# The one-hot mask product over 8 partitions in bf16 instead of 128 in float32r

## The chip, the cores and the metric

One core of a Trainium2 chip runs the kernel. The metric is the device time of one execution in microseconds, the median of three runs.

## The reference

Two transformer-like layers work on 16 sequences of 256 tokens with 128 channels. Layer 0 has windowed sigmoid attention and then a block with full attention over the 16 rows that share a position and a mixture of 8 experts; layer 1 is a selective state-space block and a gated network with ternary weights. The change concerns the experts alone:

```
logits = flat @ router_w.T + router_b
probs = softmax(logits)
_, top_i = top_k(probs, 2)
assign = max(top_i, axis=-1)
out = zeros_like(flat)
for e in range(8):
    he = gelu(flat @ w1[e].T + b1[e])
    oe = he @ w2[e].T + b2[e]
    out = where((assign == e)[:, None], oe, out)
return layernorm(h + out)
```

Every token has one expert, `assign`. All eight are computed for every token.

## The kernel before

The work is cut into 16 tiles of 256 tokens. The kernel is written engine by engine, with semaphores set by hand, and goes through three phases: `step_a` (layer 0's first half, until about 131 us), `step_b` (its second half, with the experts) and `step_c` (layer 1, from about 445 us). Within each, a loop over n runs one pass for each tile, and a pass mixes pieces of several tiles: in `step_b` the experts of tile n, the projection and norms of tiles n+1 to n+3, the attention scores of tile n+4 and the input of tile n+5. For n = -6 to -1 only the parts of later tiles run (`filling`, `late_filling`); from n = 11 on parts fall away one by one as the tiles run out, and at n = 13 to 15 `fill` puts first pieces of layer 1 in their place. The order of each engine's instructions is that of the code.

How an expert is chosen: DVE makes a one-hot `hot` of `assign` (tokens on partitions). TensorE transposes it into PSUM, 8 partitions by 256 tokens (L1946), and ScalarE copies that into the first 8 partitions of `hotT` (L791, and L754 for the first tile; semaphore b_hotT). The other 120 partitions of `hotT` are zero, set once by POOL (L476). `up(n, q, e)` (L1784) multiplies the matrix `negsel[:, e, :]`, in whose first 8 partitions row e is 0 and the others are -1e12, by `hotT` (L1789): every channel of a token gets 0 where its expert is e, and -1e12 otherwise. Onto that it adds the product of the expert's first weights with the tokens, in three parts (L1716, L1717, L1718 in `product`), for which weights and tokens were split into a high and a low float32r part. ScalarE's gelu (L738) turns the masked tokens into zero. `down(n, e)` (L1792, products at L1796) multiplies `he` by the expert's second weights, in plain fp32, and accumulates over the experts in bank ACC. One fp32 product appears as two instructions in the profile, so a `down` is four. The bias of the second weights is added by a product of `hotT` with `b_e2` (L1899, in fp32, four instructions), which starts the accumulation.

TensorE's order in a pass (`step_b`, L1868): `up` 0, `up` 1, the output projection of tile n+2 (L1735), the scores of tile n+4 (`scores`: L1807 and 64 instructions L1729, which use a quarter of the array's rows each), the bias product (L1899), `up` 2, `down` 0, `down` 1, `up` 3, a turn (transposes, L1711) of `t_xn`, `down` 2, `up` 4, `down` 3, the turn of `t_h`, `up` 5, `down` 4, the router product (L1926), the projection of tile n+5 (nine float32r products at L1716 to L1718), the transposes of `hot` (L1946), `up` 6, `down` 5, `up` 7, the messages (L1820, 64 instructions that use a quarter of the array's columns each, after waiting for b_hotT), `down` 6, `down` 7, the turn of `t_ctx`. `up` e waits for gelu e-2, `down` e for gelu e. There are two buffers `he`, so gelu e waits for `down` e-2 as well. ScalarE loads a function table each time that it changes between exp and gelu.

Constants come in by DMA during `step_a`: group "b" of the loads (L325) holds `c_negsel`, into `stage_negsel`, and DVE casts it to `negsel` at n = 8 of `step_a` (L1137).

Of the kernel before, what the change touches and what calls it, by code (L numbers as in the profile page):

```python
# [5 lines left out]
F32 = mybir.dt.float32  # L6
BF16 = mybir.dt.bfloat16
F32R = mybir.dt.float32r
U32 = mybir.dt.uint32
ALU = mybir.AluOpType  # L10
ACT = mybir.ActivationFunctionType
AX = mybir.AxisListType

P = 128
D = 128
NB, NT = 16, 256
# [6 lines left out]
NE = 8  # L23
# [5 lines left out]
NEG = -1e12  # L29
ATT_SCALE = float(HD) ** -0.5  # L30
LANES = (0, 1)
# [113 lines left out]
def build(nc, a, out):  # L145
    with ExitStack() as ctx:
        def sb(name, shape, dt=F32):
            return ctx.enter_context(nc.sbuf_tensor(name, shape, dt))

        def sem(name):  # L150
            return ctx.enter_context(nc.semaphore(name))

        ps = ctx.enter_context(nc.psum_tensor("ps", [P, 8, 512], F32))
# [42 lines left out]
        fill_done, cast_ready, expA_ready, zero_ready = (sem(n) for n in (  # L196
            "fill_done", "cast_ready", "expA_ready", "zero_ready"))
# [4 lines left out]
        def vec(name, c=0):  # L202
            return pp[:, PP[name][1] + c:PP[name][1] + c + 1]

        def tok(name, k=2):
            return [sb(f"{name}{l}", [P, k, D]) for l in LANES]
# [7 lines left out]
        def flat3(t):  # L214
# [5 lines left out]
        hTh, hTl = ([sb(f"{n}{k}", [P, NT], F32R) for k in range(4)] for n in ("hTh", "hTl"))  # L220
        w_e2 = sb("w_e2", [P, NE, D])
        rows = sb("rows", [P, 7, D])
        he = [sb(f"he{c}", [P, NT]) for c in range(2)]
        t_h = [sb(f"t_h{k}", [P, 2, D]) for k in range(4)]
        t_yo, t_on, t_z, t_o = (tok("t_" + n) for n in ("yo", "on", "z", "o"))
        hotT = [sb(f"hotT{l}", [P, NT], F32R) for l in LANES]


        x = sb("x", [P, 2 * NB, D])
# [5 lines left out]
        band = sb("band", [P, NBLK * SPAN], BF16)  # L235
        same = sb("same", [P, NBLK * BLK], BF16)
        stage_f = [sb("stage_rep", [P, P]), sb("stage_band", [P, NBLK * SPAN]), sb("stage_same", [P, NBLK * BLK]),
                   sb("stage_negsel", [P, NE, P])]
        t_xn, t_y, t_zn, t_ctx = (tok("t_" + n) for n in ("xn", "y", "zn", "ctx"))
        t_xb = [sb(f"t_xb{k}", [P, 2, D]) for k in range(4)]  # L240

# [17 lines left out]
        hT = chan("hT")  # L259


        negsel = sb("negsel", [P, NE, P], F32R)
        b_e2 = sb("b_e2", [P, D])
        w_router = sb("w_router", [P, NE])
        router_b = sb("router_b", [P, 2, NE])
        iota = sb("iota", [P, NE])
# [75 lines left out]
        S = {n: sem(n) for n in SEMS}  # L342
# [6 lines left out]
        LATE, HE, ACC = 4, 5, 7  # L349
# [35 lines left out]
        def qkv(n):  # L385

            return HE if n < -1 else 0
# [79 lines left out]
        def _(pool):  # L467
# [4 lines left out]
            pool.memset(minus[:, :], -1.0).then_inc(fill_done, 1)  # L472
            pool.memset(eps1[:, :], 1.0 + EPS).then_inc(fill_done, 1)
            pool.memset(eps2[:, :], EPS * EPS).then_inc(fill_done, 1)
            for l in LANES:
                pool.memset(hotT[l][:, :].bitcast(F32), 0.0).then_inc(fill_done, 1)  # L476
            pool.wait_ge(fill_done, 8)
            pool.wait_ge(w_loaded["a"], W_ALL["a"])

            def scale_shift(l, n, ready, src, tmp, dst, g, b, done):  # L480
# [195 lines left out]
        def _(act):  # L676
# [17 lines left out]
            def transposed(l, b, n, t_ps, done):  # L694

                act.wait_ge(t_ps, n)
                act.activation(xh[l][:, :], ps[:, b, 0:NT], ACT.Copy).then_inc(done, 1)
# [43 lines left out]
            def late_filling(n, q, have):  # L741
                l, o = q % 2, 1 - q % 2
                act.wait_ge(S["b_sm"], n + 4)
                act.activation(ex[o][:, :, :], sm[o][:, :, :], ACT.Exp, scale=ATT_SCALE).then_inc(S["b_ex"], 1)
                if have(1):
                    act.wait_ge(S["b_lg"], n + 2)
                    act.activation(le[o][:, :, :], lg[o][:, :, :], ACT.Exp).then_inc(S["b_le"], 1)
                transposed(o, ACC, n + 6, S["b_t_ps"], S["b_xh"])
                act.wait_ge(S["b_qk_ps"], n + 6)
                act.activation(mov[o][:, :], ps[:, HE, NT:2 * NT], ACT.Identity, bias=vec("bk")).then_inc(S["b_kT"], 1)  # L750
                four_heads(o, HE, S["b_hbd"], bqm)
                if have(1):
                    act.wait_ge(S["b_hott_ps"], n + 2)
                    act.activation(hotT[o][0:NE, :], ps[0:NE, LATE, 0:NT], ACT.Copy).then_inc(S["b_hotT"], 1)  # L754
                act.wait_ge(S["b_ht_ps"], n + 3)
                act.activation(hT[l][:, :], ps[:, LATE, 0:NT], ACT.Copy)
                act.activation(hTh[(q + 2) % 4][:, :], ps[:, LATE, 0:NT], ACT.Copy).then_inc(S["b_hT"], 1)
                act.wait_ge(S["b_ctxt_ps"], n + 4)
                act.activation(msgT[o][:, :], ps[:, HE + 1, 0:NT], ACT.Identity, bias=vec("bv")).then_inc(S["b_msgT"], 1)

            def step_b(n, q, have):
                if n in (-2, -1):
                    late_filling(n, q, have)
                    return
                l, o = q % 2, 1 - q % 2
                if have(0):
                    gelu(n, l, 0)
                    gelu(n, l, 1)
                if have(3):
                    act.wait_ge(S["b_sm"], n + 4)  # L770
                    act.activation(ex[o][:, :, :], sm[o][:, :, :], ACT.Exp, scale=ATT_SCALE).then_inc(S["b_ex"], 1)
                if have(1):
                    act.wait_ge(S["b_lg"], n + 2)
                    act.activation(le[o][:, :, :], lg[o][:, :, :], ACT.Exp).then_inc(S["b_le"], 1)
                if have(0):
                    gelu(n, l, 2)
                    gelu(n, l, 3)
                if have(5):
                    transposed(o, LATE, n + 6, S["b_t_ps"], S["b_xh"])
                fill(n, 0)  # L780
                if have(0):
                    gelu(n, l, 4)
                if have(2):
                    act.wait_ge(S["b_ht_ps"], n + 3)
                    act.activation(hT[l][:, :], ps[:, LATE, 0:NT], ACT.Copy)
                    act.activation(hTh[(q + 2) % 4][:, :], ps[:, LATE, 0:NT], ACT.Copy).then_inc(S["b_hT"], 1)
                if have(0):
                    gelu(n, l, 5)
                if have(1):
                    act.wait_ge(S["b_hott_ps"], n + 2)  # L790
                    act.activation(hotT[o][0:NE, :], ps[0:NE, LATE, 0:NT], ACT.Copy).then_inc(S["b_hotT"], 1)  # L791
                if have(5):
                    act.wait_ge(S["b_qk_ps"], n + 6)
                    act.activation(mov[o][:, :], ps[:, qkv(n) + 1, 0:NT], ACT.Identity, bias=vec("bk")).then_inc(S["b_kT"], 1)
                if have(0):
                    gelu(n, l, 6)
                    gelu(n, l, 7)
                if have(5):
                    four_heads(o, qkv(n), S["b_hbd"], bqm)
                if have(3):  # L800

                    act.wait_ge(S["b_ctxt_ps"], n + 4)
                    act.activation(msgT[o][:, :], ps[:, LATE, 0:NT], ACT.Identity, bias=vec("bv")
                                   ).then_inc(S["b_msgT"], 1)
# [254 lines left out]
            for n in range(-6, NB + 1):  # L1059
                step_b(n, n % 4, within(n))  # L1060
                fill(n, 1)
# [641 lines left out]
        def _(pe):  # L1703
# [80 lines left out]
            def up(n, q, e):  # L1784

                if e >= 2:
                    pe.wait_ge(he_ready, n * NE + (e - 1))
                bk = ps[:, HE + e % 2, 0:NT]
                pe.matmul(bk, negsel[:, e, :], hotT[q % 2][:, :], start=True, stop=True, skip_group_check=True)  # L1789
                product(bk, we_h[:, e, :], we_l[:, e, :], hTh[q][:, :], hTl[q][:, :], False).then_inc(he_ps, 1)  # L1790

            def down(n, e):  # L1792
# [75 lines left out]
            def step_b(n, q, have):  # L1868
                l, o = q % 2, 1 - q % 2
# [24 lines left out]
                if have(0):  # L1894

                    if have(-1):
                        pe.wait_ge(b_sum_read, n)
                    for c in range(2):
                        pe.matmul(ps[:, ACC, P * c:P * c + P], hotT[l][:, P * c:P * c + P].bitcast(F32), b_e2[:, :],  # L1899
                                  start=(c == 0), stop=True, skip_group_check=True)  # L1900
                    up(n, q, 2)
                    down(n, 0)
                    down(n, 1)
                    up(n, q, 3)
# [368 lines left out]
            for n in range(-6, NB + 1):  # L2273
                step_b(n, n % 4, within(n))
# [8 lines left out]
def lay_out(inp):  # L2283

    import numpy as np
    f = np.float32
    v = {k: np.asarray(t) for k, t in inp.items()}
    p = np.arange(P)
    r = {"x": v["L0_attn_x"]}
# [7 lines left out]
    r["w_router"] = v["L0_ffn_router_w"].T  # L2297
    r["w_e1"] = v["L0_ffn_w1"].transpose(2, 0, 1)
    r["w_e2"] = v["L0_ffn_w2"].transpose(2, 0, 1)
    r["b_e2"] = np.concatenate([v["L0_ffn_b2"], np.zeros((P - NE, D), f)], 0)  # L2300
    r["rows"] = np.broadcast_to(np.stack([v[n] for n in (
        "L0_attn_gamma", "L0_attn_beta", "L0_ffn_out_b", "L0_ffn_ln1_g", "L0_ffn_ln1_b", "L0_ffn_ln2_g",
        "L0_ffn_ln2_b")])[None], (P, 7, D))
# [29 lines left out]
    own = (p % BLK)[:, None] // NB == np.arange(BLK)[None, :] // NB  # L2333
    r["c_same"] = np.tile(np.where(own, 0.0, NEG).astype(f), (1, NBLK))
    e = np.arange(NE)
    r["c_negsel"] = np.zeros((P, NE, P), f)
    r["c_negsel"][0:NE] = np.where(e[:, None, None] == e[None, :, None], 0.0, NEG)
    r["c_iota"] = np.broadcast_to(e.astype(f), (P, NE))
    r["c_bmask"] = (p[:, None] // CH == np.arange(16)[None, :]).astype(f)
    t = np.arange(NT)[None, :]  # L2340
# [19 lines left out]
```

## Time and profile before

| | |
|---|---|
| runs | 912.69, 912.71, 902.07 us; median 912.69 |
| profiled execution | 912.69 us; span of its instructions 910.9 us |
| mean granted clock of TensorE | 0.917 of full |
| busy: TensorE / DVE / ScalarE / POOL | 782.0 / 655.5 / 586.7 / 441.0 us |
| passes n = 0 to 15 of `step_b` | 197.2 to about 445 us |
| L1789, the product that is changed | 128 instructions |

The time of an execution is its span and 1.8 us around it. PE is TensorE's products and PEld its weight loads, which run ahead of the products; ACT is ScalarE. A product's recorded duration is its latency: in a row of products the starts lie closer together than that. The arrays' shapes stand as rows*columns of the array and then partitions x columns of the moving operand. "f32" stands for both fp32 and float32r.

### The profile page before, as it was taken

Reading aid. Unit: us, or ns where it says so; the run is one execution under the profiler, and the core shown is the slowest. Engines: PE = TensorE matmul, PEld = TensorE weight load, DVE = VectorE, ACT = ScalarE, POOL = GpSimd, SP = SyncE. Lnnn points to the kernel's source line nnn. Section 1 sums busy time; section 2 is a strip of 40 time slices with the busy share of each in tenths; the row PEclk is TensorE's granted clock in tenths of the full one; section 3 lists DMA queues with packets and bytes.
Section 4 is the critical chain, followed back from the end, with each engine's and each line's share of the span. In section 5 each row is a group of like instructions: output and inputs, shape, how many; then the busy total and the mean of one; then the engine's idle time right before and its main releaser. Section 6 shows DMA issues by size and latency. Waiting matters only on the chain.

```text
span 910.9 us, 21586 instructions
## 1 busy us (share of the span) xinstructions
PE 782.0 (86%) x8256; PEld 661.9 (73%) x8256; DVE 655.5 (72%) x1974; ACT 586.7 (64%) x1118; POOL 441.0 (48%) x776
## 2 busy tenths in 40 slices
PE   4978863899999999878768679999999999989996
PEld 4877752789989898867546457777778777767885
DVE  3587763777999999763699958686776867775532
ACT  4586861356767676746787569595867949555641
POOL 2477664233656565455588735436353533434101
PEclk9997985559999999999786889999999999999998
DMA  8400001200000000000000000000000000000000
GB/s 271 146 26 20 21 19 51 56 1 2 3 2 3 2 3 2 2 2 1 1 1 0 1 1 1 1 1 13 1 13 1 2 11 1 13 0 12 13 1 24
DMA packets 22406, 16.95 MB, mean 19 GB/s; under 512 B 2848, under 2 KB 20640, under 8 KB 22048
## 3 DMA queue, kind: packets, MB, share of 16 engines
q1 hardware_dynamic: 21296, 14.95, 5.4%
q8 instruction: 66, 1.08, 0.5%
q10 hardware_dynamic: 1008, 0.63, 0.3%
q14 instruction: 36, 0.29, 0.1%
HBM read 11.38 MB, written 4.19 MB: 17 GB/s over the span
## 4 chain that ended last, share of the span: by engine, by line
PE 56%; DVE 20%; ACT 9%; POOL 8%; issue 6%; DMA 1%; ACTq 0%; POOLq 0%; SPq 0%; DVEq 0%
PE ps L1716 9%; PE ps L1718 8%; PE ps L1717 8%; PE ps L1729 7%; PE ps L1796 6%; PE ps L2161 3%; DVE wall L1375 3%; PE ps L1735 2%; PE ps L1711 2%; PE ps L2020 2%; ACT tau L706 1%; ACT hbd L688 1%; PE ps L1789 1%; PE ps L2074 1%; PE ps L1820 1%
## 5 line engine op out<-in xcount | busy, mean ns | idle before, releaser
L1716 PE MATMUL ps<-h_h,wh_h 128*128 128x512 f32 x256 | 106.2, 415 | 1.4 <-DVE raw L1514 1.2
L1718 PE MATMUL ps<-h_l,wh_h 128*128 128x512 f32 x256 | 101.0, 395 | 0.0
L1717 PE MATMUL ps<-h_h,wh_l 128*128 128x512 f32 x256 | 100.8, 394 | 0.0
L1796 PE MATMUL ps<-w_e,he 128*128 128x128 f32 x512 | 78.2, 286 | 12.7 <-ACT he L738 12.3
L1796 PEld LDWEIGHTS ps<-w_e,he 128*128 128x128 f32 x512 | 67.0, 196 | 17.4 <-ACT he L738 16.9
L1729 PEld LDWEIGHTS ps<-mov,hbd 32*128 32x128 f32 x2048 | 77.7, 230 | 1.3 <-issue 1.3
L1729 PE MATMUL ps<-mov,hbd 32*128 32x32 f32 (+1 forms) x2048 | 76.8, 306 | 1.0 <-issue 1.0
L584 POOL TENSOR_TENSOR term<-term 128x224 f32<-128x224 f32 (+2 forms) x48 | 37.9, 790 | 79.0 <-DVE term L1406 76.5
L738 ACT ACTIVATE he<-ps,pp 128x256 f32<-128x256 f32 x128 | 58.6, 472 | 21.2 <-PE ps L1718 19.7
L1514 DVE SCALAR_TENSOR_TENSOR raw<-ps,pp,gate 128x512 f32<-128x512 f32 x32 | 23.8, 749 | 49.5 <-ACT gate L921 49.3
L1375 DVE TENSOR_TENSOR wall<-dec,wall 128x224 f32<-128x224 f32 (+6 forms) x112 | 48.7, 435 | 14.6 <-ACT dec L876 11.3
L1716 PEld LDWEIGHTS ps<-h_h,wh_h 128*128 128x128 f32 x256 | 48.5, 190 | 14.1 <-issue 2.7
L1718 PEld LDWEIGHTS ps<-h_l,wh_h 128*128 128x128 f32 x256 | 48.5, 189 | 10.8
L1717 PEld LDWEIGHTS ps<-h_h,wh_l 128*128 128x128 f32 x256 | 48.7, 190 | 9.2
L117 POOL TENSOR_TENSOR b_ln_ve<-b_ln_mv,eps 128x2 f32<-128x2 f32 x64 | 12.9, 202 | 79.9 <-DVE b_ln_mv L111 79.9
L1789 PE MATMUL ps<-hotT,negsel 128*128 128x256 f32 x128 | 46.5, 363 | 2.5 <-ACT he L738 2.5
L118 POOL TENSOR_TENSOR b_ln_rs<-b_ln_ve,half 128x2 f32<-128x2 f32 x64 | 46.0, 718 | 5.0
L706 ACT ACTIVATE tau<-ps 128x768 f32<-128x768 f32 x32 | 24.2, 809 | 27.2 <-PE ps L1729 27.2
L946 ACT ACTIVATE hid<-ps,pp 128x512 f32<-128x512 f32 x20 | 13.6, 687 | 39.2 <-PE ps L1718 39.2
L118 POOL TENSOR_TENSOR a_ln_rs<-a_ln_ve,half 128x2 f32<-128x2 f32 x48 | 35.5, 739 | 3.8
L921 ACT ACTIVATE gate<-ps,pp 128x512 f32<-128x512 f32 x32 | 21.8, 686 | 23.7 <-PE ps L1718 23.6
L1717 PE MATMUL ps<-hTh,we_l 128*128 128x256 f32 x128 | 36.9, 288 | 0.0
(299 smaller groups left out, 2522.8 us busy)
## 6 DMA issues: line engine op xcount, KB each, us to landing
x<-in_x SPq DMA_DIRECT2D x16, 128.0 KB
w_h<-in_w_h SPq DMA_DIRECT2D x2, 1024.0 KB, 8.0
x<-x SPq DMA_DIRECT2D x16, 128.0 KB, 1.8
xB<-x SPq DMA_DIRECT2D x32, 64.0 KB
out_x<-xB SPq DMA_DIRECT2D x32, 64.0 KB
w_m<-in_w_m SPq DMA_DIRECT2D x3, 256.0 KB, 3.5
stage_negsel<-in_c_negsel SPq DMA_DIRECT2D x1, 512.0 KB, 4.9
xB<-in_w_e SPq DMA_DIRECT2D x1, 512.0 KB, 6.0
```

The lines of the kernel that those rows point to most:

```text
L118: pool.tensor_tensor(self.rs[l][:, :], self.ve[l][:, :], half[:, 0:self.k], ALU.pow).then_inc(self.rstd_ready, 1)
L584: chain.link(pool.tensor_tensor(y[:, :, j:CH], y[:, :, j:CH], wide[:, HALF - 1 - j, :, j:CH], ALU.add))
L706: act.activation(tau[l][:, 2 * k:2 * k + 2, :], ps[:, 4 * l + 2 * k:4 * l + 2 * k + 2, 0:NBLK * SPAN], ACT.Sigmoid, scale=ATT_SCALE).then_ ...
L738: act.activation(he[e % 2][:, :], ps[:, HE + e % 2, 0:NT], ACT.Gelu, bias=vec("b1", e)).then_inc(he_ready, 1)
L1375: ins = dve.tensor_tensor(wall[l][:, :, CH - 1 - j, j:CH], dec[l][:, 0, :, j:CH], wall[l][:, :, CH - j, j - 1:CH - 1], ALU.mult)
L1716: pe.matmul(dst, a_h, b_h, start=start, stop=True, skip_group_check=True)
L1717: pe.matmul(dst, a_l, b_h, start=False, stop=True, skip_group_check=True)
L1718: return pe.matmul(dst, a_h, b_l, start=False, stop=True, skip_group_check=True)
L1729: return pe.matmul(dst, hbd[l][heads(g), j, :, :].rearrange("p h s -> p (h s)"), mov[l][heads(g), BLK * j:BLK * j + w], start=False, stop= ...
L1789: pe.matmul(bk, negsel[:, e, :], hotT[q % 2][:, :], start=True, stop=True, skip_group_check=True)
L1796: last = pe.matmul(ps[:, ACC, P * c:P * c + P], he[e % 2][:, P * c:P * c + P], w_e2[:, e, :], start=False, stop=True, skip_group_check=True)
L2161: last = pe.matmul(ps[:, last_bank(b), P * c:P * c + P], src[:, k, P * c:P * c + P], w_m3[:, k, :], start=(k == 0), stop=(k == HID - 1))
```

## The change

`negsel` and `hotT` shrink to 8 partitions. A second copy of the one-hot in bf16, `hotTb`, is made by ScalarE, and the mask product in `up` takes it, with `negsel` in bf16 as well. The bias product in fp32 takes the 8 partitions of `hotT` and of `b_e2`. The memsets of `hotT` go, as do the zero rows of `c_negsel` and `b_e2`. The place of `he` in SBUF changes.

```diff
-        he = [sb(f"he{c}", [P, NT]) for c in range(2)]
+        negsel = sb("negsel", [NE, NE, P], BF16)
...
-        hotT = [sb(f"hotT{l}", [P, NT], F32R) for l in LANES]
+        hotT = [sb(f"hotT{l}", [NE, NT]) for l in LANES]
...
-                   sb("stage_negsel", [P, NE, P])]
+                   sb("stage_negsel", [NE, NE, P])]
...
-        negsel = sb("negsel", [P, NE, P], F32R)
-        b_e2 = sb("b_e2", [P, D])
+        he = [sb(f"he{c}", [P, NT]) for c in range(2)]
+        hotTb = [sb(f"hotTb{l}", [NE, NT], BF16) for l in LANES]
+        b_e2 = sb("b_e2", [NE, D])
...
-            for l in LANES:
-                pool.memset(hotT[l][:, :].bitcast(F32), 0.0).then_inc(fill_done, 1)
-            pool.wait_ge(fill_done, 8)
+            pool.wait_ge(fill_done, 6)
...
-                    act.activation(hotT[o][0:NE, :], ps[0:NE, LATE, 0:NT], ACT.Copy).then_inc(S["b_hotT"], 1)
+                    act.activation(hotT[o][:, :], ps[0:NE, LATE, 0:NT], ACT.Copy)
+                    act.activation(hotTb[o][:, :], ps[0:NE, LATE, 0:NT], ACT.Copy).then_inc(S["b_hotT"], 1)
...
-                pe.matmul(bk, negsel[:, e, :], hotT[q % 2][:, :], start=True, stop=True, skip_group_check=True)
+                pe.matmul(bk, negsel[:, e, :], hotTb[q % 2][:, :], start=True, stop=True, skip_group_check=True)
...
-                        pe.matmul(ps[:, ACC, P * c:P * c + P], hotT[l][:, P * c:P * c + P].bitcast(F32), b_e2[:, :],
+                        pe.matmul(ps[:, ACC, P * c:P * c + P], hotT[l][:, P * c:P * c + P], b_e2[:, :],
...
-    r["b_e2"] = np.concatenate([v["L0_ffn_b2"], np.zeros((P - NE, D), f)], 0)
+    r["b_e2"] = v["L0_ffn_b2"]
...
-    r["c_negsel"] = np.zeros((P, NE, P), f)
-    r["c_negsel"][0:NE] = np.where(e[:, None, None] == e[None, :, None], 0.0, NEG)
+    r["c_negsel"] = np.where(e[:, None, None] == e[None, :, None], 0.0, NEG).astype(f) * np.ones((1, 1, P), f)
```

The two ScalarE lines change in `late_filling` too.

## Rows read from the trace of the kernel before

**Rows 1.** The page: busy tenths and TensorE's granted clock in 40 slices.
```profile
PE   4978863899999999878768679999999999989996
...
PEclk9997985559999999999786889999999999999998
```

**Rows 2.** Windows: length, busy PE, PEld, DVE, ACT, POOL, then granted clock, DMA.
```profile
197.20:209.40 12.20, 12.20 (x108) 11.74 (x107) 5.57 (x15) 7.05 (x10) 3.56 (x5) 0.50 0.01 1
...
216.70:367.10 150.40, 142.84 (x2253) 134.13 (x2251) 139.25 (x486) 109.70 (x222) 87.80 (x138) 1.00 0.01 2
```

**Rows 3.** Groups by line, 197 to 445 us: busy us, mean ns, idle before.
```profile
L1789 PE MATMUL ps<-hotT,negsel 128*128 128x256 f32 x128 | 46.5, 363 | 2.5 <-ACT he L738 2.5
```

**Rows 4.** The chain that ended last, one pass: start us, us, what.
```profile
306.85 0.35 PE ps L1711 x2
...
311.64 0.46 PE ps L1796 x4
...
312.16 0.42 ACT L738
...
313.98 0.71 PE ps L1796 x4
...
315.62 0.22 PE ps L1711 x2
```

**Rows 5.** Timeline at 304.5 us, an `up` behind a `down`: start us, us, instruction.
```profile
304.31 0.28 PE L1796 MATMUL ps<-w_e,he 128*128 128x128 f32 x1
...
304.54 0.28 PE L1716 MATMUL ps<-hTh,we_h 128*128 128x256 f32 x1
```

**Rows 6.** Timeline at 308.5 us, the first product of the scores.
```profile
308.32 0.28 PE L1735 MATMUL ps<-wf,msgT 128*128 128x128 f32 x1
308.52 0.10 PEld L1807 LDWEIGHTS ps<-same,rep 32*128 32x128 bf16 x3
308.52 0.28 PE L1807 MATMUL ps<-same,rep 32*128 32x256 bf16 x2
```

**Rows 7.** Timeline from 310.5 us, the end of the scores.
```profile
310.25 0.27 PE L1729 MATMUL ps<-mov,hbd 32*128 32x32 f32 x1
310.45 0.41 PEld L1899 LDWEIGHTS ps<-b_e,hotT 128*128 128x128 f32 x3
...
310.67 0.50 PE L1899 MATMUL ps<-b_e,hotT 128*128 128x128 f32 x3
```

**Rows 8.** Timeline around 303.3 us, the transposes of `hot`.
```profile
303.05 0.18 DVE L1303 TENSOR_TENSOR lg<-lg,lmx 128x16 f32<-128x16 f32 x1
303.06 0.28 PE L1718 MATMUL ps<-xl,wf_h 128*128 128x256 f32 x1
...
303.28 0.27 PE L1946 MATMUL ps<-ident,hot 128*8 128x128 f32 x1
...
303.39 0.27 PE L1946 MATMUL ps<-ident,hot 128*8 128x128 f32 x1
...
303.62 0.28 PE L1716 MATMUL ps<-hTh,we_h 128*128 128x256 f32 x1
```

**Rows 9.** Timeline at 200.0 us, the scores' first product at the low clock.
```profile
199.67 0.42 PE L1735 MATMUL ps<-wf,msgT 128*128 128x128 f32 x1
...
200.02 0.39 PE L1807 MATMUL ps<-same,rep 32*128 32x256 bf16 x1
```

**Rows 10.** Timelines of PE in late passes; in brackets idle before, and releaser.
```profile
391.25 0.44 PE L1711 MATMUL ps<-ident,t_h 128*128 128x128 f32 x2 [1.99 <-POOL t_h L519]
...
393.73 0.59 PE L1946 MATMUL ps<-ident,hot 128*8 128x128 f32 x2 [0.68 <-DVE lg L1303]
...
443.12 1.66 PE L2074 MATMUL ps<-prod,ones 32*128 32x384 f32 x8 [3.76 <-POOL prod L562]
```

**Rows 11.** Timeline of ACT from 303.6 us, the copy of the one-hot.
```profile
303.70 0.37 ACT L791 ACTIVATE hotT<-ps 8x256 fp32r<-8x256 f32 x1 [1.84 <-PE ps L1946]
303.98 0.45 ACT L794 ACTIVATE mov<-ps,pp 128x256 f32<-128x256 f32 x1
```

More of the change, by code:

```diff
@@ L790, in step_b @@
                     act.wait_ge(S["b_hott_ps"], n + 2)
-                    act.activation(hotT[o][0:NE, :], ps[0:NE, LATE, 0:NT], ACT.Copy).then_inc(S["b_hotT"], 1)
+                    act.activation(hotT[o][:, :], ps[0:NE, LATE, 0:NT], ACT.Copy)
+                    act.activation(hotTb[o][:, :], ps[0:NE, LATE, 0:NT], ACT.Copy).then_inc(S["b_hotT"], 1)
                 if have(5):
```

## The prediction

> **What bounds the kernel now.** I read the page first. TensorE is busy for 782 of 910.9 us, and the slices show where the clock is down [rows 1]. The change touches layer 0's second half alone, the sixteen passes of `step_b` from 197 to 445 us, so I went on to the windows of that stretch. In ten passes (n = 1 to 10, 216.7 to 367.1 us, so 15.04 us each) TensorE is busy for 142.8 of 150.4 us at a granted clock of 1.00; no other engine is as full (DVE is next with 139.3). In the pass before them, 197.2 to 209.4 us stand at 0.50, the 1.2 GHz level, with TensorE busy all the time [rows 2]. The product that is changed, L1789, is there 128 times, eight to a pass [rows 3]. Then the chain of one pass: it stays on TensorE from one piece to the next, but for one place. After the first `down` (L1796, ending 312.10) ScalarE loads a table and computes `he`, and TensorE goes on only at 313.98; that length is ScalarE's, 1.88 us. TensorE has in it the second `down` (0.46), `up` 3 (four products of 0.12) and a turn (0.22), 1.15 us, and then idles for 0.7 to 0.75. The turn of `t_ctx` takes 0.35 there and the turn of `t_h` 0.22 [rows 4]. So a pass is TensorE's, except that `up` 3 has 0.7 us of cover.
>
> **The change part by part.** (a) The `negsel` product. Its contraction shrinks from 128 partitions to 8. The 256 columns that it streams stay, and the number of its instructions stays 128. Does it get shorter? As it is, between two fp32 products, it fills a slot like any other: L1796 starts at 304.31, L1716 at 304.54, so `negsel` plus that last L1796 take 0.23, and the next, L1717, starts 0.12 later: 0.35 us from the last old product to L1717 [rows 5]. A product of 32 partitions and 256 bf16 columns is in the trace too: L1807, recorded with 0.28 us, as long as L1716 [rows 5, 6]. So nothing is saved by the smaller contraction or by bf16.
>
> What the change brings is a change of the array's shape. The scores' first product (L1807, 32*128) follows L1735 (128*128): that starts at 308.32, and L1807 starts at 308.52, 0.20 later where 0.11 is usual, and its weight load, otherwise ahead by a whole product, also starts only at 308.52 [rows 6]. The way back is in the trace as well: the last L1729 (32*128) starts at 310.25 and ends at 310.52, the weight load of L1899 (128*128) starts at 310.45, and the second L1899 at 310.67 [rows 7]. Both ways the new shape's first weight load begins 0.07 us before the old shape's last product ends, and that load (0.10 or so, nothing visible for the short bf16 load of L1807) lies bare. I expect 8 partitions to be run as a piece of 32, as L1807 is. Then each `up` costs: 0.20 to enter; 0.28 - 0.07 = 0.21 from `negsel`'s start to the weight load of L1716; 0.21 from that load to the next product, L1717 (as 310.45 to 310.67). That is 0.62 for what takes 0.35: 0.27 us more for each `up`.
>
> The Trainium skill (TensorEngine Tiling (Array Packing), Key Properties) says that changing the tiling mode, not merely the tile, drains TensorE. By that rule each `up` pays twice, which is what rows 6 and 7 give; without it, the sum below would be near zero.
>
> `up` 2 is an exception. It follows the bias products L1899, and those follow the scores, which are 32*128 already. L1899 also gets 8 partitions, so the way back is not paid before L1899 (0.20 saved) but behind `negsel`, and the way in is not paid at all: I take zero for `up` 2 with L1899 together (bounds -0.1 and +0.1). `up` 3 is under the 0.7 us of cover. Six are left: 6 x 0.27 = 1.62 us a pass. Two short waits disappear below that: L1946 starts at 303.28, 0.22 behind L1718 (303.06) where 0.12 is usual, because DVE's L1303 ended only at 303.23 [rows 8], and the turn of `t_ctx` takes 0.35 - 0.22 = 0.13 longer than the other [rows 4], of which 0.1 goes. That leaves 1.42 us a pass, and 14.2 us for ten.
>
> (b) The first pass. At the low clock L1735 starts at 199.67 and L1807 at 200.02: 0.35 instead of 0.21 [rows 9]. With L1807's 0.39 less 0.07 the step to the weight load is 0.32 instead of 0.21, and the bare load adds between 0.10 (as at full clock) and 0.21 (twice that), of which I take 0.16: 0.41 us an `up`. Four of them (0, 1, 3, 4; no cover here) make 1.6, three at full clock 0.8: 2.4 us.
>
> (c) The last five passes. TensorE waits for POOL and DVE: 1.99 us before the turn of `t_h` at 391.25, 0.68 before L1946 at 393.73, 3.76 before L2074 at 443.12 [rows 10]. An `up` ahead of such a wait costs nothing. Counted by the order of the code: n = 11 has four `up`s on the path (0, 1, 6, 7), n = 12 two, n = 13 three, n = 14 three, n = 15 none, its 2.2 us going into the 3.76. Twelve times 0.27: 3.2 us.
>
> (d) ScalarE's second copy of the one-hot. Its like is L791 with 0.37 us; the next instruction starts 0.28 after it, so that is the cost. ScalarE had idled for 1.84 us before it [rows 11]. Behind it are `mov` and gelu 6: `mov` starts at 303.98 and takes 0.45, gelu 6 as long. With 0.28 more it ends at about 305.2. Ahead of `down` 6, which wants it, TensorE has from L1946's end (303.7) `up` 6, `down` 5, `up` 7 and 64 message products: 1.4 us ahead of the messages alone, so 305.1, and with the drains 305.6. L1820 waits for b_hotT, which comes at about 304.4, ahead of its place. Zero; if that cover failed, 0.28 x 16 = 4.5 us.
>
> (e) Setup. Two memsets on POOL go, at a time when it waits for loads; the load of `negsel` shrinks to a sixteenth, in DVE's cast stays one instruction of as many elements a partition. `he` changes its place in SBUF, with no effect on order. Zero, bounds -0.7 and 0.
>
> Sum: 2.4 + 14.2 + 3.2 = 19.8 us. The profiled execution has a span of 910.9 and a time of 912.69, which is also the median of the three runs; the sum is added to that: 932.5, say 933 us, 2.2% slower.
>
> **Rivals.** *No drain.* L1946 writes 8 partitions (128*8). It does not look like a change of shape: its two transposes start at 303.28 and 303.39, and L1716 follows the second by 0.23, just as it follows an ordinary product in rows 5 [rows 8]. If a width of 8 is not treated as a piece, or the array needs no drain for it, `up` keeps its 0.35 us and only `up` 2 and the copy are left: 912 to 913 us. For it: that row. Against it: L1946 is a transpose, which may be run over the whole array, and L1807 and L1729 are products and both pay. This is the rival on the other side, not slower. It decides as soon as a shape change costs less than I take: the sum holds about 73 `up`s that pay, so at 0.25 us each instead of 0.27 the whole is 18.3 us, which is 2%.
>
> *More cover than I count.* DVE is busy for 139.3 of 150.4 us [rows 2] and its waits are all through the pass; if a pass has slack for half of the six `up`s, or the way out is overlapped with the load, 0.7 us a pass is left: 912.7 + 7 + 1.5 + 2 = 923 us. For it: two such waits were found. Against it: the chain of rows 4 has no other.
>
> *The clock.* The pass at 0.50 turned to 1.00 at 209.4 us, after a stretch in which only products over all 128 partitions ran [rows 2]. With two drains in each `up` and fewer partitions at work, TensorE does less in the same time. The grant may come later, or be lost in a pass behind the scores. A pass at the low clock takes some 20 to 25 us rather than 16.5, so one or two more such passes give 940 to 950 us. For it: the clock did fall in the slices between 433 and 546 us, where TensorE's own digits are lower too [rows 1]. Against it: from 381.6 us on TensorE idles for whole microseconds [rows 10] and the clock's slices there show 9 up to 433 us [rows 1].
>
> **How the numbers follow.** The forecast has 0.6, no drain 0.13, more cover 0.14, the clock 0.13. The likeliest one's own range is 927 to 940 us. The runs of before lie between 902 and 913 by themselves, so I let the range reach 913 to 950. 2% is 18.3 us, 931 us, and that is about what a measurement of this kernel can tell from no change. My sum is only 1.5 us above it, so a good third of the forecast's own chance lies within 2%: 0.40 of its 0.6 is slower, and all of the clock's 0.13; the rest of it, the more-cover case and no drain count as the same, and a run with a luckier clock as faster: 0.53 slower, 0.42 same, 0.05 faster.
>
> **What would show it.** In the profile after, L1789 should stand as 8*128, bf16, in most of its 128 places 0.20 us behind the product before it, and the weight load of L1716 0.21 behind L1789's start. Ten passes should take 16.4 us each instead of 15.04. The wait for `he` before `down` 2 should shrink from 0.75 to 0.5 us or so, the wait at L2074 from 3.76 to 1.5 or so, the two small waits should be gone. L1899 should follow L1729 at once. I am wrong in the mechanism if L1716 keeps its 0.12 behind L1789, wrong in the cover if the drains are there and the pass stays under 15.8 us, and wrong on the clock if a window between 216.7 and 380 us shows less than 1.00.

## The result and the profile after

The change makes the kernel slower: the ratio of after to before is 1.037, with a 95% interval of 1.031 to 1.043. The median after is 945.6 us (four runs), that of before 909.2 us over the four runs now to hand (the three at the head of this text had 912.7). One of the four runs after was a slow one, 977.3 us at a mean granted clock of 0.78; the ratio leaves it out and compares fast runs alone, after at 937.7 to 947.2 us and before at 902.1 to 912.7. The profiled execution took 941.17 us, its span is 939.3, so 28.4 us more than the profiled span before.

The page after, in its parts on busy time, slices and groups of instructions (busy us, mean ns, idle before):

```profile
PE 821.8 (87%) x8256; PEld 671.0 (71%) x8256; DVE 656.2 (70%) x1974; ACT 594.9 (63%) x1134; POOL 440.1 (47%) x774
...
PEclk9997875769899898978879779999999999999998
...
L737 ACT ACTIVATE he<-ps,pp 128x256 f32<-128x256 f32 x128 | 59.7, 471 | 44.7 <-PE ps L1719 40.3
...
L1717 PE MATMUL ps<-hTh,we_h 128*128 128x256 f32 x128 | 53.4, 417 | 0.0
...
L1717 PEld LDWEIGHTS ps<-hTh,we_h 128*128 128x128 f32 x128 | 25.8, 202 | 18.8 <-issue 7.6
L1790 PE MATMUL ps<-hotTb,negsel 8*128 8x256 bf16 x128 | 37.7, 294 | 2.0 <-ACT he L737 1.7
```

The mask product is now L1790 (the lines from the second copy on have moved down by one, gelu's L738 up by one). Taken alone it looks cheaper: 37.7 us of recorded time instead of 46.5 [rows 3]. The price stands at its neighbour: the weight loads of L1717, the first product behind the mask, now find 18.8 us of idle load path ahead of them, and the product itself stands with 417 ns, because it includes a load that nothing covers. In the clock's slices the row of nines that stood from slice 10 on [rows 1] is broken by sevens and eights.

The timeline of one `up` behind a `down`, at 258 us, at the full clock:

```profile
257.76 0.28 PE L1797 MATMUL ps<-w_e,he 128*128 128x128 f32 x1
...
257.97 0.09 PEld L1790 LDWEIGHTS ps<-hotTb,negsel 8*128 8x128 bf16 x1
257.97 0.28 PE L1790 MATMUL ps<-hotTb,negsel 8*128 8x256 bf16 x1
...
258.18 0.19 PEld L1717 LDWEIGHTS ps<-hTh,we_h 128*128 128x128 f32 x1
...
258.40 0.28 PE L1718 MATMUL ps<-hTh,we_l 128*128 128x256 f32 x1
```

From the start of the last `down` product to that of L1718 it takes 0.21 + 0.21 + 0.22 = 0.64 us, where [rows 5] give 0.35 for the same three steps.

Two passes in the windows (length, busy PE, PEld, DVE, ACT, POOL, then granted clock), and behind them all ten together, n = 1 to 10:

```profile
249.10:266.40 17.30, 17.30 (x227) 14.67 (x226) 14.01 (x51) 11.53 (x24) 8.94 (x14) 0.90 0.01 2
266.40:282.90 16.50, 16.03 (x227) 13.37 (x226) 14.09 (x51) 11.40 (x24) 8.94 (x14) 1.00 0.00 1
...
214.49:385.79 171.30, 170.35 (x2251) 143.98 (x2251) 139.71 (x486) 115.08 (x231) 87.55 (x138) 0.92 0.01 2
```

Two of the ten passes are as the second row, eight as the first: they lose part of the time to the 1.2 GHz level and last 0.79 us longer. Where in the pass is that? The timeline of the first of the two, with the scores' first product (L1808) and then from their end on:

```profile
251.03 0.29 PE L1808 MATMUL ps<-same,rep 32*128 32x256 bf16 x4
...
252.75 0.28 PE L1730 MATMUL ps<-mov,hbd 32*128 32x32 f32 x4
252.86 0.69 PE L1900 MATMUL ps<-b_e,hotT 8*128 8x128 f32 x4
253.39 0.27 PE L1790 MATMUL ps<-hotTb,negsel 8*128 8x256 bf16 x1
253.59 0.41 PE L1717 MATMUL ps<-hTh,we_h 128*128 128x256 f32 x1
253.81 0.41 PE L1718 MATMUL ps<-hTh,we_l 128*128 128x256 f32 x1
...
256.38 0.58 PE L1717 MATMUL ps<-hTh,we_h 128*128 128x256 f32 x1
```

L1718 has 0.41 us instead of 0.28: the clock fell just behind a stretch in which the scores (32 rows each), the bias product (8) and `up` 2's mask (8) follow one another, 2.5 us in all, and it lasted into `up` 3. So the wait for `he`, 0.75 us before, is filled up entirely in such a pass. In the other kind the chain that ended last still shows it:

```profile
270.31 0.51 PE ps L1900 x4
270.83 0.11 PE ps L1790
270.94 0.32 PE ps L1717
...
272.01 0.42 ACT L737
...
273.84 0.71 PE ps L1797 x4
274.55 0.21 PE ps L1790
274.76 0.32 PE ps L1717
...
278.70 0.22 PE ps L1947 x2
...
282.67 0.26 PE ps L1712 x2
```

By their ends, a mask product costs 0.21 and the product behind it 0.32, before 0.12 each: 0.29 us more for an `up`. `up` 2 is the exception that was forecast: 0.11, and the bias product takes 0.51. L1947 and the turn of `t_ctx` no longer wait (0.22, and 0.26 for 0.35 in [rows 4]).

Where the 28.4 us lie, by the start of each pass's first mask product: ten passes 171.3 instead of 150.4, +20.9; of this 14.6 are 10 x (16.50 - 15.04) and 6.3 are eight lapses of 0.79. The pass n = 0 takes 21.7 instead of 19.5, +2.2. The passes 11 to 14 take 74.0 instead of 63.8, +10.1. What is ahead of n = 0 was 4.4 shorter, since in this execution TensorE had a clock of 0.95 from 178.0 to 185.5 us and 0.74 up to 192.8, where before it had 0.50 from 177.0 to 197.2; what follows n = 14 was 0.5 shorter. The windows of n = 12 and n = 14, whose lengths make up 7.9 of the 10.1:

```profile
401.97:423.02 21.05, 17.80 (x147) 13.84 (x146) 11.56 (x44) 9.18 (x17) 8.22 (x17) 0.71 0.00 1
439.08:459.77 20.69, 18.83 (x107) 14.86 (x107) 5.75 (x30) 12.38 (x25) 9.81 (x18) 0.75 0.00 1
```

and the same passes of the kernel before:

```profile
381.62:398.81 17.19, 12.43 (x148) 11.56 (x147) 11.37 (x43) 8.80 (x16) 8.22 (x17) 0.90 0.00 1
414.26:430.91 16.65, 13.26 (x109) 11.74 (x108) 5.75 (x30) 11.85 (x24) 9.82 (x18) 1.00 0.00 1
```

### The profile page after: what moved, and what is told of

The parts are those of the page before. It is cut to its first block, busy times and chain, and to the rows that moved or that the text cites. A ratio compares the mean times of both kernels' runs of the same rounds, so it can differ in the third digit from the quotient of the medians.

```text
span 939.3 us, 21600 instructions
## 1 busy us (share of the span) xinstructions
PE 821.8 (87%) x8256; PEld 671.0 (71%) x8256; DVE 656.2 (70%) x1974; ACT 594.9 (63%) x1134; POOL 440.1 (47%) x774
## 4 chain that ended last, share of the span: by engine, by line
PE 62%; DVE 19%; ACT 7%; POOL 6%; issue 4%; DMA 1%; ACTq 0%; POOLq 0%; SPq 0%; DVEq 0%
PE ps L1717 12%; PE ps L1719 8%; PE ps L1718 8%; PE ps L1797 7%; PE ps L1730 6%; PE ps L2162 3%; PE ps L1790 3%; DVE wall L1376 3%; PE ps L1736 2%; PE ps L1712 2%; PE ps L2021 1%; ACT tau L705 1%; PE ps L2075 1%; ACT hbd L687 1%; PE ps L1821 1%
## 5 line engine op out<-in xcount | busy, mean ns | idle before, releaser
L1717 PE MATMUL ps<-h_h,wh_h 128*128 128x512 f32 x256 | 106.0, 414 | 1.4 <-DVE raw L1515 1.2
L1718 PE MATMUL ps<-h_h,wh_l 128*128 128x512 f32 x256 | 100.7, 393 | 0.0
L1797 PE MATMUL ps<-w_e,he 128*128 128x128 f32 x512 | 86.8, 309 | 3.9 <-ACT he L737 3.6
L1797 PEld LDWEIGHTS ps<-w_e,he 128*128 128x128 f32 x512 | 76.6, 221 | 6.2 <-ACT he L737 5.6
L1730 PEld LDWEIGHTS ps<-mov,hbd 32*128 32x128 f32 x2048 | 73.4, 220 | 0.0
L1730 PE MATMUL ps<-mov,hbd 32*128 32x32 f32 (+1 forms) x2048 | 72.2, 296 | 0.0
L1717 PEld LDWEIGHTS ps<-h_h,wh_h 128*128 128x128 f32 x256 | 48.7, 190 | 14.1 <-issue 2.7
L1718 PEld LDWEIGHTS ps<-h_h,wh_l 128*128 128x128 f32 x256 | 48.5, 190 | 9.1
L1717 PE MATMUL ps<-hTh,we_h 128*128 128x256 f32 x128 | 53.4, 417 | 0.0
L1790 PE MATMUL ps<-hotTb,negsel 8*128 8x256 bf16 x128 | 37.7, 294 | 2.0 <-ACT he L737 1.7
L1717 PEld LDWEIGHTS ps<-hTh,we_h 128*128 128x128 f32 x128 | 25.8, 202 | 18.8 <-issue 7.6
L1718 PE MATMUL ps<-hTh,we_l 128*128 128x256 f32 x128 | 38.9, 304 | 0.0
L1719 PE MATMUL ps<-hTl,we_h 128*128 128x256 f32 x128 | 38.9, 304 | 0.0
```

The lines of the kernel that those rows point to most:

```text
L1717: pe.matmul(dst, a_h, b_h, start=start, stop=True, skip_group_check=True)
L1718: pe.matmul(dst, a_l, b_h, start=False, stop=True, skip_group_check=True)
L1719: return pe.matmul(dst, a_h, b_l, start=False, stop=True, skip_group_check=True)
L1730: return pe.matmul(dst, hbd[l][heads(g), j, :, :].rearrange("p h s -> p (h s)"), mov[l][heads(g), BLK * j:BLK * j + w], start=False, stop= ...
L1790: pe.matmul(bk, negsel[:, e, :], hotTb[q % 2][:, :], start=True, stop=True, skip_group_check=True)
L1797: last = pe.matmul(ps[:, ACC, P * c:P * c + P], he[e % 2][:, P * c:P * c + P], w_e2[:, e, :], start=False, stop=True, skip_group_check=True)
```

## The experiments

Two questions were open. Is it the shape alone that costs, or also the bf16 and the copy? And what takes the clock: the few rows behind the scores (theory A), or the drains spread over the pass (theory B)? Drain here means what TensorE waits at a change of the array's shape: 0.20 to 0.21 us from one product's start to the next, where 0.12 is usual. Each count of passes below comes from one profiled execution of its kernel. In the diffs, lines are cut to the operands that matter.

**Type and copy without the shape** (e1, on the kernel before). The rows beyond 8 of `hotTb` are zero.

```diff
-        negsel = sb("negsel", [P, NE, P], F32R)
+        negsel = sb("negsel", [P, NE, P], BF16)
+        hotTb = [sb(f"hotTb{l}", [P, NT], BF16) for l in LANES]
...
-                    act.activation(hotT[o][0:NE, :], ps[0:NE, LATE, 0:NT], ACT.Copy).then_inc(S["b_hotT"], 1)
+                    act.activation(hotT[o][0:NE, :], ps[0:NE, LATE, 0:NT], ACT.Copy)
+                    act.activation(hotTb[o][0:NE, :], ps[0:NE, LATE, 0:NT], ACT.Copy).then_inc(S["b_hotT"], 1)
...
-                pe.matmul(bk, negsel[:, e, :], hotT[q % 2][:, :],
+                pe.matmul(bk, negsel[:, e, :], hotTb[q % 2][:, :],
```

> Mask product in bf16 over all 128 partitions, bias product over 128, and the second copy of the one-hot on ScalarE: the type and the copy of the change without its shape. If the shape is the cost: passes 1 to 10 at 15.0 us, granted clock 1.00 from 216 to 380 us, total within 0.5% of before (905 to 913 us). If the second copy or bf16 cost: passes above 15.3 us, total 4 us or more above before.

Measured: 907.4 us, ratio 1.002 (0.998 to 1.006). The window of its ten passes:

```profile
208.70:358.90 150.20, 142.49 (x2254) 132.25 (x2251) 139.11 (x486) 112.58 (x231) 87.69 (x138) 1.00 0.01 2
```

15.02 us a pass. The copy on ScalarE and the bf16 cost nothing that can be measured here.

**The shape without type and copy** (e2, on the kernel before).

```diff
-                pe.matmul(bk, negsel[:, e, :], hotT[q % 2][:, :],
+                pe.matmul(bk, negsel[0:NE, e, :], hotT[q % 2][0:NE, :],
...
-                        pe.matmul(..., hotT[l][:, P * c:P * c + P].bitcast(F32), b_e2[:, :],
+                        pe.matmul(..., hotT[l][0:NE, P * c:P * c + P].bitcast(F32), b_e2[0:NE, :],
```

> Mask product in float32r as before, but over 8 partitions; bias product over 8 as well; no second copy: the shape of the change without its type. If the shape is the cost: the same two changes of shape in each up, and the weight load of the mask product, 0.10 us in float32r, now lies bare as well: 0.10 for each of six ups more than the change as made, passes of 17.1 us where the clock stays and 17.9 where it lapses, total 950 to 956 us. If bf16 is the cost: passes at 15.0 us, total as before.

Measured: 947.9 us, ratio 1.046 (1.038 to 1.055). The chain that ended last, two `up`s in it (the second behind the wait for `he`), and the window of the ten passes:

```profile
302.88 0.52 PE ps L1899 x4
303.40 0.12 PE ps L1789
303.51 0.32 PE ps L1716
...
307.12 0.31 PE ps L1789
307.43 0.32 PE ps L1716
```

```profile
213.10:384.30 171.20, 167.48 (x2252) 140.99 (x2251) 140.03 (x486) 112.59 (x221) 87.58 (x138) 1.00 0.01 2
```

The mask product takes 0.31 here and 0.21 in bf16: the 0.10 of the bare float32r load, as expected, and only where the shape changes (0.12 for `up` 2, which needs no change). 17.12 us a pass, as expected; the total is 2 us below what was expected. The Trainium skill (TensorE: Matmul & The Clock Gate, LDWEIGHTS (loading the stationary operand)) says that a weight load's time follows from its columns, not from its rows; by that rule 8 rows by 128 columns cost a whole load, and the trace agrees: the load of 8 rows for L1789 lies bare for 0.10 us, as does that of 128 rows for L1716 behind it. What was not expected is the clock: 1.00 in all ten passes, though the stretch behind the scores is as narrow as in the change as made. This profile is of the fastest of four executions, 942.3 us at a mean granted clock of 0.913; the others took 945.9 to 951.9 us at 0.894 to 0.910, and whether they kept the clock in all ten passes isn't shown.

**Narrow behind the scores alone** (e3), **everywhere else** (e4). Both kernels carry both versions of mask and one-hot and differ in the choice:

```diff
+                if e == 2:        # e4: e != 2
+                    pe.matmul(bk, negselb[:, e, :], hotTb[q % 2][:, :],
+                else:
+                    pe.matmul(bk, negsel[:, e, :], hotT[q % 2][:, :],
...
-                        pe.matmul(..., hotT[l][:, P * c:P * c + P].bitcast(F32), b_e2[:, :],
+                        pe.matmul(..., hotT[l][0:NE, P * c:P * c + P].bitcast(F32), b_e2[0:NE, :],
```

The last two lines are e3's alone.

> 8 partitions only in the stretch behind the scores: the bias product and the mask product of up 2; the seven other mask products as before. Theory A (the clock lapses because the scores, the bias product and up 2's mask together make one long stretch with few rows at work): passes at 15.0 us where the clock stays, but most passes still have a stretch at 0.50 and then last 15.6 to 15.9 us; total 914 to 920 us. Theory B (the drains spread over the whole pass lower the activity): no stretch at 0.50 between 216 and 380 us, passes 15.0 us, total as before.

Measured: 912.8 us, ratio 1.007 (1.003 to 1.011). There are passes of two kinds, four of them with a lapse and never two of these in a row; here the first two passes:

```profile
210.07:225.12 15.05, 14.29 (x228) 13.32 (x226) 13.92 (x50) 11.26 (x25) 7.29 (x13) 1.00 0.01 3
225.12:240.66 15.54, 15.54 (x228) 14.79 (x226) 13.87 (x50) 11.23 (x24) 8.93 (x14) 0.89 0.01 2
```

> The other way round: 8 partitions for the mask products of the seven ups other than up 2; bias product and up 2 over 128 as before. Theory A: no stretch at 0.50 between 216 and 380 us, all ten passes at 16.5 us, total 930 to 936 us. Theory B: stretches at 0.50 stay in most passes, which last 17.3 us, total 940 us or more.

Measured: 931.1 us, ratio 1.027 (1.019 to 1.034). Its ten passes, and its n = 12:

```profile
215.40:380.10 164.70, 159.95 (x2252) 134.91 (x2251) 140.10 (x486) 114.06 (x231) 87.62 (x138) 1.00 0.01 2
396.20:416.30 20.10, 16.46 (x148) 13.02 (x147) 11.40 (x44) 9.17 (x17) 8.22 (x17) 0.75 0.00 1
```

Theory A fits the ten passes: the narrow stretch alone brings lapses (and by itself it costs no other time: 15.05 in the undisturbed pass), all the drains without it bring none. It overstated them, though: 4 of 10 lapse, not most, and such a pass lasts 15.54 us, not 15.6 to 15.9. The ratio of e4 is 2.7%, but its interval begins at 1.9%. The full level throughout and 16.47 us a pass is what the prediction had for the change. In n = 12 the clock goes even so.

**Two masks next to each other** (e5, on the change as made).

```diff
-                    up(n, q, 0)
-                    up(n, q, 1)
+                    mask(q, 0)
+                    mask(q, 1)
+                    up(n, q, 0, True)
+                    up(n, q, 1, True)
```

> The change as made, but the mask products of up 0 and up 1 stand next to each other ahead of both ups' weight products, so that the two share one way in and one way out. If each change of shape costs its drain and the bare load: 0.30 us less a pass, so undisturbed passes of 16.2 us (16.5 in the change as made). If the cost lies in the mask products themselves, whatever their order: 16.5 us. Where the clock lapses depends on where the passes then lie and is not predicted; total 935 to 944 us.

Measured: 934.5 us, ratio 1.031 (1.025 to 1.036). The profile is of an execution of 946.6 us at a mean granted clock of 0.881; the other three took 930.1 to 936.4 us at 0.897 to 0.903, so its ten lapses are more than usual for this kernel:

```profile
216.70:386.70 170.00, 170.00 (x2251) 145.26 (x2250) 138.56 (x486) 114.43 (x231) 87.57 (x138) 0.90 0.01 2
```

```profile
301.76 0.32 PE ps L1797 x2
302.08 0.32 PE ps L1717
302.40 0.12 PE ps L1718
302.51 0.12 PE ps L1719
302.63 0.12 PE ps L1717
```

L1797 is the mask product here. Two masks take 0.32 together, and the second `up`'s L1717 is back at 0.12. By the same steps two `up`s of the change have 0.21 + 0.32 twice, so 0.30 is saved, as expected. All ten passes lapse here and take 17.00 us, where the lapsing passes of the change take 17.29. An undisturbed pass isn't in this profile, so the 16.2 stays unseen.

**72 and 64 partitions** (e6, e7, on the kernel before).

```diff
-                pe.matmul(bk, negsel[:, e, :], hotT[q % 2][:, :],
+                pe.matmul(bk, negsel[0:72, e, :], hotT[q % 2][0:72, :],    # e7: 0:64
```

> Mask product in float32r over 72 of the 128 partitions (the other 56 are zeros and are left out), all else as before. If what costs is the array's shape, which for 72 partitions is still the whole array: passes of 15.0 us, total as before within 0.5%. If any product over fewer partitions than its neighbours costs: passes of 17 us and more.

> The same with 64 partitions, half of the array. Shape theory: the two changes of shape and the bare float32r load return, now for seven ups (up 2 enters from the whole array, since the bias product stays whole): 7 x 0.35 = 2.4 us, passes of 17.4 to 17.5 us, total 938 to 952 us. Granted clock 1.00 in the passes, because no stretch with few rows is added behind the scores. If only pieces of a quarter of the rows cost: 15.0 us.

Measured: 911.2 us for 72, ratio 1.005 (1.003 to 1.008); 944.2 us for 64, ratio 1.042 (1.036 to 1.047). The windows of the ten passes of 72 partitions, and of its n = 12:

```profile
212.20:362.50 150.30, 142.72 (x2251) 134.32 (x2251) 138.93 (x486) 109.79 (x222) 87.79 (x138) 1.00 0.01 2
377.10:396.20 19.10, 14.35 (x149) 13.47 (x147) 11.39 (x43) 8.93 (x16) 8.24 (x17) 0.73 0.00 1
```

and the ten passes of 64:

```profile
216.40:390.90 174.50, 170.79 (x2251) 142.83 (x2250) 140.01 (x486) 112.51 (x221) 87.70 (x138) 1.00 0.01 2
```

15.03 against 17.45 us a pass. The step lies between 64 and 72 rows, and fewer rows as such cost nothing: 72 are as fast as 128. The profile writes the two forms as 72*128 and 64*128; that the first is run on the whole array and the second as a piece of it is inferred from the step. The half per cent of the 72 is not from the ten passes; its profile shows n = 12 and 13 at a lower clock than before's, which isn't explained by any change of shape.

**The narrow stretch in float32r** (e8): as e3, but `negsel[0:NE, e, :]` and `hotT[q % 2][0:NE, :]` for `e == 2`, without the second copy.

> 8 partitions for the bias product and up 2's mask product as in the kernel with this alone in bf16, but in float32r and without the second copy. That kernel lost the clock in every other pass (15.54 and 15.04 us); the kernel with all masks in float32r over 8 did not lose it. If the type decides about the clock: no stretch at 0.50 in the passes, 15.0 us each. If only the place of the passes in time decides: lapses in about every other pass, as with bf16, total 909 to 916 us.

Measured: 913.0 us, ratio 1.007 (1.003 to 1.010); passes of 15.05 and of 15.54 us again, four lapses in ten. The bf16 isn't needed for them.

**All narrow but up 7** (e9): as e2, with `negsel[:, e, :]` and `hotT[q % 2][:, :]` for `e == 7`.

> As the kernel with all mask products in float32r over 8 partitions and the bias product over 8, but up 7's mask over 128 again. One up less pays: 17.12 - 0.35 = 16.8 us for a pass that keeps its clock. That kernel had the narrow stretch behind the scores and yet kept the clock in all ten passes. If this was only because of where its passes fell in time, stretches at 0.50 return here in some passes (17.5 us); if float32r or the longer drains keep the clock up, all ten passes stand at 16.8 us.

Measured: 943.1 us, ratio 1.040 (1.034 to 1.045). Two of its passes:

```profile
254.70:271.40 16.70, 16.32 (x226) 13.96 (x225) 14.06 (x50) 11.22 (x23) 8.94 (x14) 1.00 0.01 2
355.10:372.70 17.60, 17.60 (x227) 15.24 (x226) 14.09 (x51) 11.36 (x23) 8.93 (x14) 0.90 0.01 2
```

Lapses are back in two of the ten (the other is the first, 19.12 us). So neither the type nor the longer drains, which e9 has too, protect the clock. What is left for e2 is where its passes fell in time, or the one execution that was profiled; neither is settled.

**The bias product wide again** (e10, on the change as made): `hotT` and `b_e2` with 128 partitions and zero rows, all masks still over 8 in bf16.

> The change as made, but the bias product over 128 partitions again (hotT and b_e2 with their zero rows), up 2's mask still over 8 in bf16. The way back to the whole array is then paid before the bias product, and up 2 pays its own two changes: 16.7 us a pass (16.5 in the change as made, undisturbed). Theory A with the bias product as the part that matters: no stretch at 0.50 in the ten passes, total 932 to 938 us. If up 2's mask alone is enough: passes of 17.5 us among them, total above 940 us.

Measured: 935.9 us, ratio 1.032 (1.026 to 1.038).

```profile
218.10:385.50 167.40, 162.65 (x2252) 135.27 (x2251) 140.18 (x486) 114.31 (x231) 87.78 (x138) 1.00 0.01 2
```

16.74 us a pass and no lapse. It is 0.24 slower in each undisturbed pass than the change, and yet not slower on the whole (3.2% against 3.7%, with intervals that overlap): ten times 0.24 is less than the 6.3 us of the change's lapses.

Counted over the profiles: in the six kernels with a narrow bias product and a narrow `up` 2 (the change, e2, e3, e5, e8, e9), 28 of 60 passes lapse (8, 0, 4, 10, 4, 2). In the six that lack one of the two or both (before, e1, e4, e6, e7, e10), none of 60. Without e5, whose profiled execution was unusual, they are 18 of 50. The nearest pair is before and e8: they differ in the rows of the bias product and of `up` 2's mask alone. As e2 shows, a zero in one execution can also be chance, so the split between the two groups is stronger than any one kernel's count. A narrow bias product with a wide `up` 2 was not run.

No version came out ahead of the kernel before. Each part of the change is at best free (e1), since a product over 128 partitions takes no longer than one over 8 (0.12 us in a row, and 0.11 for `up` 2's after the change).

## Why the prediction was right or wrong

- *The bound.* Right: what lengthened TensorE's products lengthened the pass, but for `up` 3. The wait for `he` behind it shrank from 0.75 to 0.47 us (0.5 forecast), and the one before L2074, now L2075, from 3.76 to 1.40 (1.5 forecast).
- *The size of an `up`.* Forecast 0.62 for 0.35, 0.27 more; measured 0.64, and 16.50 us for an undisturbed pass where 15.04 + 1.42 = 16.46 were worked out. `up` 3 lies under the wait for `he`, and the two small waits that vanish stand in the chain. `up` 2 with the bias product, forecast at zero, takes 0.94 for 0.88 up to L1717. The prediction's "about 73 `up`s that pay" is its sum divided by 0.27; by its own count they are 60, 7 and 12, so 79, which changes no result. The Trainium skill (TensorEngine Tiling (Array Packing), Key Properties) says that changing the mode drains TensorE. The runs agree: with 72 rows a pass takes nothing more, with 64 it takes 2.42 us more, 0.35 for each of the seven `up`s that nothing covers.
- *The copy and the setup.* Right, zero (e1).
- *No drain, the rival on the other side.* Wrong. It read L1946, 128*8, as a small shape that costs nothing. After the change L1947 itself still costs nothing to enter (0.22 for two), but the mask product behind it pays 0.21, as behind a whole-array product. So the transpose behaves as whole-array work.
- *More cover.* Wrong; there was none beyond what the chain of before showed.
- *The clock.* This is the step that failed. The forecast took the ten passes at 1.00 and gave the clock 0.13. It lapsed in eight of ten, 6.3 us, and the sign that the prediction had named for this is there: windows at 0.90 between 216.7 and 380 us. The rival had the place right, behind the scores, but not the form: it reckoned with one or two whole passes at the low clock, and it was eight short lapses of 0.79 us. Its evidence against itself was that from 381.6 us on TensorE idles for whole microseconds and the slices still show 9. The slices are too coarse for that, as n = 12 of the kernel before stands at 0.90. And it compared with stretches in which TensorE idles; what counted in the ten passes was a stretch in which it is busy with few rows, and I did not look for the narrowest place of the pass and what the change does there. That the bias product and `up` 2 lie in one piece behind the scores was seen, but only as a saving.
- *The last passes.* Forecast 3.2 us, measured 10.1. The term was mis-sized. n = 12 and n = 14 stand at 0.71 and 0.75 where they had 0.90 and 1.00. e4, with no narrow stretch behind the scores, has n = 12 at 0.75 as well, so the drains may do it there; but e6, with no change of shape, shows 0.73, and in e7, with all its drains, n = 12 takes 16.79 us at 1.00. Where these passes keep about the clock of before, the forecast fits: in e10, with all masks narrow, n = 12 stands at 0.90 as before, and the passes 11 to 14 take 3.9 us more than the 63.8 of before.

```profile
385.48:453.26 67.78, 60.49 (x560) 48.32 (x559) 37.97 (x155) 40.62 (x78) 32.97 (x64) 0.95 0.01 1
401.90:418.62 16.72, 14.51 (x147) 11.41 (x147) 11.42 (x44) 9.20 (x17) 8.28 (x17) 0.90 0.00 1
```

  So what the term left out is the clock. How much of that loss is the change's and how much this execution's stays open; e6 has 3.5 us more in these passes without any change of shape.
- *The total.* 19.8 us more were forecast; 28.4 were found between the profiled spans, and they would be 32.8 if the part ahead of n = 0, which the change leaves nearly as it was, had not been 4.4 shorter by its clock. The ratio's 3.7% are about 34 us. The median after, 945.6 us, lies in the stated range of 913 to 950, but above the 927 to 940 of the forecast itself: the drains were forecast well, and the clock brought most of the rest. e4 and e10, which lose no clock in the ten passes, stand at 2.7% and 3.2%.

## What to carry to other kernels

A product over few partitions is not a cheap product: it streams the same columns, and if its neighbours use the whole array, it costs a drain on either side and bare weight loads, here 0.29 us more for one that had cost 0.12. Padding with zeros to the neighbours' shape is the faster form here (e1 against the change), and if a small shape must be, put such products next to each other or behind others of that shape. Before taking rows away where the array already works with a part of its rows, look at the granted clock behind that stretch: a saving of rows can cost the clock for the products that follow (0.79 us in eight of ten passes here).

## What was not expected of the hardware

The granted clock fell behind stretches in which TensorE was busy throughout, with 8 to 32 rows (scores, bias product, mask: 2.5 us), and not behind the 0.75 us in which it idled. The same sequence of instructions kept the clock in one pass and lost it in another: 0 of 10 passes with a period of 17.12 us (e2), 2 of 10 at 16.7 (e9), 8 of 10 at 16.5 to 17.3 (the change). That it depends on where the sequence falls in time is a guess from this, which no run tests by itself. And the bare load shows its type: 0.10 us more for each mask product in float32r (e2) than in bf16 (the change). The Trainium skill (TensorE: Matmul & The Clock Gate, Weight-path perf modes — Fast Weight Load (FWL) and DoubleRow) has a fast weight load for 128 weights of a type other than fp32. The trace agrees if float32r is counted as fp32: 0.09 us are recorded for the bf16 load of L1790 and 0.18 for the float32r load of the same 8 rows in e2.
